# Top-8 experts: where the first two weight pieces are split, and which engine turns the choice to bf16

### What does this kernel compute?

```python
def _L1_ffn_ref(hidden_states, gate_w, w_gate, w_up, w_down):   # E = 32 experts, 96 wide
    probs = jax.nn.softmax(x @ gate_w, axis=-1)
    w, sel = jax.lax.top_k(probs, K)                            # K = 8
    w = w / jnp.sum(w, axis=-1, keepdims=True)
    ...
    pos = jnp.arange(P) - start[se]                             # place in the expert's queue
    slot = jnp.where(pos < C, se * C + pos, E * C)              # capacity C = 2 * (T*K // E)
    ...
    g = jnp.einsum('ech,ehi->eci', xg, w_gate)
    u = jnp.einsum('ech,ehi->eci', xg, w_up)
    y = jnp.einsum('eci,eih->ech', jax.nn.silu(g) * u, w_down).reshape(E * C, H)
    out = jnp.zeros((T + 1, H), x.dtype).at[t_slot].add(w_slot[:, None] * y)
```

### What was edited?

The two splits of pieces 0 and 1 leave the first block's GpSimd program and become the first two rounds of the second block's splitting loop; SyncE now waits in the first block for the two loads instead of copying the rows. The copy of `row_of` by DMA moves to the start of the second block. Piece i is loaded when piece i-2 is split, for every i from 2 on. TensorE waits for the splits before `up` of group 0 too. The choice's bf16 copy is made by ScalarE, behind its first two silus, instead of VectorE; and VectorE computes the weight from `rest` in one operation beside it, no longer from `chosen`.

```diff
--- before.py
+++ after.py
@@ -820,9 +820,8 @@
                 sp.dma_start(router[:, :, :], w.router.rearrange("(k p) e -> p k e", p=P)).then_inc(s.router_in, 16)
                 load_piece(sp, 0, s.even_in)
                 load_piece(sp, 1, s.odd_in)
-                sp.wait_ge(s.rows_step, 16)
-                sp.dma_start(row_of[E:2 * E, :].bitcast(F32), row_of[0:E, :].bitcast(F32)).then_inc(s.rows_copied, 16)
-                sp.wait_ge(s.rows_copied, 16)
+                sp.wait_ge(s.even_in, 16)
+                sp.wait_ge(s.odd_in, 16)
 
             @block.gpsimd
             def _(pool):
@@ -848,42 +847,37 @@
                                                      ALU.subtract))
                     step(ins)
                     step.settle()
-                for i in range(2):
-                    high, low = part_of(i)
-                    pool.wait_ge((s.even_in, s.odd_in)[i], 16)
-                    nc.gpsimd.tensor_copy(high, raw[:, i, :]).then_inc(s.piece_high, 1)
-                    pool.wait_ge(s.piece_high, i + 1)
-                    nc.gpsimd.tensor_tensor(low, raw[:, i, :], high, ALU.subtract)
 
         layer_norm(nc, sb, c, psum, x, normed, None, parts=tokens,
-                   aside=("router_in even_in odd_in piece_high rows_step rows_copied", first_pieces))
+                   aside=("router_in even_in odd_in rows_step", first_pieces))
 
         def unit(u):
             v, t = divmod(u, PER)
             g, n = divmod(v, NB)
             return v, g, n, t
 
-        with signals(nc, "even_in odd_in piece_high piece_ready dve_step logits_ready max_ready exp_ready "
-                         "chosen_ready count_ready weight_ready weight_turned weight_high weight_split up_ready "
+        with signals(nc, "even_in odd_in rows_copied piece_high piece_ready dve_step logits_ready max_ready exp_ready "
+                         "picked chosen_ready count_ready weight_ready weight_turned weight_high weight_split up_ready "
                          "silu_ready spread product_ready hidden_ready down_ready added") as s, nc.Block() as block:
             @block.sync
             def _(sp):
+                sp.dma_start(row_of[E:2 * E, :].bitcast(F32), row_of[0:E, :].bitcast(F32)).then_inc(s.rows_copied, 16)
                 for i in range(2, 3 * GROUPS):
-                    if i >= 4:
-                        sp.wait_ge(s.piece_ready, i - 3)
+                    sp.wait_ge(s.piece_ready, i - 1)
                     load_piece(sp, i, (s.even_in, s.odd_in)[i % 2])
                 sp.wait_ge(s.even_in, 16 * (3 * GROUPS // 2 - 1))
                 sp.wait_ge(s.odd_in, 16 * (3 * GROUPS // 2 - 1))
 
             @block.gpsimd
             def _(pool):
-                for i in range(2, 3 * GROUPS):
+                for i in range(3 * GROUPS):
                     high, low = part_of(i)
-                    pool.wait_ge((s.even_in, s.odd_in)[i % 2], 16 * (i // 2))
+                    if i >= 2:
+                        pool.wait_ge((s.even_in, s.odd_in)[i % 2], 16 * (i // 2))
                     if i // 3 >= 2:
                         pool.wait_ge(s.down_ready, NB * PER * (i // 3 - 1))
                     nc.gpsimd.tensor_copy(high, raw[:, i % 2, :]).then_inc(s.piece_high, 1)
-                    pool.wait_ge(s.piece_high, i - 1)
+                    pool.wait_ge(s.piece_high, i + 1)
                     nc.gpsimd.tensor_tensor(low, raw[:, i % 2, :], high, ALU.subtract).then_inc(s.piece_ready, 1)
 
             @block.tensor
@@ -900,8 +894,8 @@
 
                 def up(u):
                     v, g, n, t = unit(u)
-                    if t == 0 and n == 0 and g > 0:
-                        pe.wait_ge(s.piece_ready, 3 * g)
+                    if t == 0 and n == 0:
+                        pe.wait_ge(s.piece_ready, 3 * g + 2)
                     if u >= 2:
                         pe.wait_ge(s.product_ready, u - 1)
                     cols = slice(n * BANK, (n + 1) * BANK)
@@ -918,13 +912,14 @@
                     v, g, n, t = unit(u)
                     if u == 0:
                         pe.wait_ge(s.weight_split, 4)
+                        pe.wait_ge(s.rows_copied, 16)
                     nc.tensor.matmul(psum[:, 4 + u % 2, :], row_of[:, (g * PER + t) * P:(g * PER + t + 1) * P],
                                      weight_t[:, n * BANK:(n + 1) * BANK], start=True, stop=True).then_inc(s.spread, 1)
 
                 def down(u):
                     v, g, n, t = unit(u)
                     if t == 0 and n == 0:
-                        pe.wait_ge(s.piece_ready, 3 * g + 1)
+                        pe.wait_ge(s.piece_ready, 3 * g + 3)
                     pe.wait_ge(s.hidden_ready, u + 1)
                     if t == 0 and v >= 1:
                         pe.wait_ge(s.added, v)
@@ -974,6 +969,8 @@
                     nc.scalar.activation(silu[:, u % 2, :], psum[:, u % 2, :], ACT.Silu).then_inc(s.silu_ready, 1)
                 gate(0)
                 gate(1)
+                act.wait_ge(s.picked, 1)
+                nc.scalar.activation(chosen_b[:, :, :], chosen[:, :, :], ACT.Copy).then_inc(s.chosen_ready, 1)
                 for j in range(4):
                     act.wait_ge(s.weight_turned, j + 1)
                     nc.scalar.activation(weight_t[0:2 * E, j * BANK:(j + 1) * BANK], psum[0:2 * E, 4 + j, :], ACT.Copy)\
@@ -1004,10 +1001,9 @@
                     step(nc.vector.match_replace(rest[:, m, :], top[:, m, :], prob[:, m, :], -1.0))
                 step.settle()
                 step(nc.vector.reciprocal(total[:, :], total[:, :]))
-                step(nc.vector.tensor_scalar(chosen[:, :, :], rest[:, :, :], 0.0, None, ALU.is_lt))
-                step.settle()
-                nc.vector.tensor_copy(chosen_b[:, :, :], chosen[:, :, :]).then_inc(s.chosen_ready, 1)
-                step(nc.vector.tensor_tensor(weight[:, :, :], prob[:, :, :], chosen[:, :, :], ALU.mult))
+                nc.vector.tensor_scalar(chosen[:, :, :], rest[:, :, :], 0.0, None, ALU.is_lt).then_inc(s.picked, 1)
+                step(nc.vector.scalar_tensor_tensor(out=weight[:, :, :], in0=rest[:, :, :], scalar=0.0, in1=prob[:, :, :],
+                                                    op0=ALU.is_lt, op1=ALU.mult))
                 step.settle()
                 step(nc.vector.tensor_tensor(weight[:, :, :], weight[:, :, :],
                                              total[:, :, None].to_broadcast([P, TILES, E]), ALU.mult))
```

### What did one profiled run look like?

One profiled execution on the slowest core, in us unless ns is written; L12 is line 12 of the kernel. 1 busy time (PEld: TensorE's weight loads), 2 busy tenths in 40 slices (PEclk: granted clock), 3 DMA queues, 4 the chain that ended last, 5 costly groups with the idle time before them and its releaser, 6 DMA issues. The chain is left out here.

```text
span 4547.6 us, 60155 instructions
## 1 busy us (share of the span) xinstructions
PE 3674.5 (81%) x23213; PEld 3124.0 (69%) x23246; DVE 2612.6 (57%) x4877; ACT 1542.7 (34%) x2830; POOL 1006.0 (22%) x714
## 2 busy tenths in 40 slices
PE   4888888888888888867456574786899969959998
PEld 3888888888888888855222264675788856648887
DVE  3666666666666666653666744343566655536665
ACT  2444444444444444432433332122111114421111
POOL 2111111111111111122676524002211020040110
PEclk7999999999999999988777787796899979969999
DMA  2000000000000000022000033751100033310000
GB/s 75 25 22 25 25 25 25 25 25 25 25 25 25 25 25 25 2 73 81 2 0 0 14 99 85 182 134 40 42 22 8 1 99 99 85 60 1 22 8 19
DMA packets 125466, 185.04 MB, mean 41 GB/s; under 512 B 47456, under 2 KB 93952, under 8 KB 121024
## 3 DMA queue, kind: packets, MB, share of 16 engines
q1 hardware_dynamic: 122112, 172.81, 12.9%
q0 software_dynamic: 3072, 8.39, 0.6%
HBM read 132.72 MB, written 47.14 MB: 40 GB/s over the span
## 5 line engine op out<-in xcount | busy, mean ns | idle before, releaser
L3469 DVE SCALAR_TENSOR_TENSOR conv<-psum,w_conv,conv 128x511 f32<-128x511 f32 (+2 forms) x576 | 424.8, 747 | 170.9 <-ACT conv L3370 157.3
L974 ACT ACTIVATE silu<-psum 128x512 f32<-128x512 f32 x192 | 114.8, 598 | 764.1 <-PE psum L911 764.1
L3610 DVE COPY_PREDICATED inv_t<-below_t,psum 128x512 f32<-128x512 int8 x192 | 140.3, 731 | 306.2 <-PE psum L3313 305.2
L1208 PE MATMUL psum<-read,ident 128*128 128x512 f32 x256 | 179.3, 839 | 162.8 <-DVE read L1361 103.6
L1044 DVE TENSOR_TENSOR product<-silu,psum 128x512 f32<-128x512 f32 x192 | 131.8, 687 | 310.6 <-ACT silu L974 309.2
L1353 DVE TENSOR_TENSOR_SCAN state<-decay,drive 128x1024 f32<-128x1024 f32 x64 | 213.7, 3344 | 94.4 <-ACT decay L1273 87.6
L933 PE MATMUL psum<-downh,hiddenl 128*128 128x256 f32 x768 | 221.7, 289 | 25.0 <-DVE x L1034 16.4
L3370 ACT ACTIVATE conv<-psum,w_conv 128x512 f32<-128x512 f32 x192 | 130.9, 683 | 323.2 <-PE psum L3193 323.1
L1208 PEld LDWEIGHTS psum<-read,ident 128*128 128x128 f32 x256 | 60.2, 255 | 238.4 <-DVE read L1361 119.8
L1316 POOL TENSOR_TENSOR drive<-delta_x,b_row 128x1024 f32<-128x1024 f32 x64 | 199.6, 3125 | 91.9 <-ACT b_row L1257 91.6
L933 PE MATMUL psum<-downh,hiddenh 128*128 128x256 f32 x768 | 219.9, 286 | 0.0
(11 more groups left out here) (570 smaller groups left out, 10201.5 us busy)
## 6 DMA issues: line engine op xcount, KB each, us to landing
log_rows<-L_attn_a_rows SPq DMA_DIRECT2D x16, 1024.0 KB, 4.9
normed<-L_attn_a_rows SPq DMA_DIRECT2D x16, 1024.0 KB, 4.7
ks<-L_attn_a_stack_k SPq DMA_DIRECT2D x32, 448.0 KB, 7.2
raw<-L_ffn_experts SPq DMA_DIRECT2D x16, 768.0 KB, 4.4
L_attn_a_stack_k<-flat_k SPq DMA_DIRECT2D x24, 392.0 KB, 5.3
qs<-L_attn_a_stack_q SPq DMA_DIRECT2D x32, 280.0 KB, 5.8
qs<-L_attn_b_stack_q SPq DMA_DIRECT2D x32, 256.0 KB, 4.5
ks<-L_attn_b_stack_k SPq DMA_DIRECT2D x32, 256.0 KB, 4.8
```

The lines of the kernel that those rows point to most:

```text
L1208: mm = nc.tensor.matmul(psum[:, y_bank(b, k), :], c.ident[:, :], read[:, g % 3, k * BANK:(k + 1) * BANK], start=(n == 0), stop=(n == N - 1))
L3469: ins = nc.vector.scalar_tensor_tensor(out=conv[:, h % 2, u, back:SEQ], in0=psum[:, 4 + u % 2, 0:SEQ - back], scalar=w_conv[:, u % 3, TAPS ...
L3610: nc.vector.copy_predicated(inv_t[:, g, :, :], below_t[:, n:n + 1, :].to_broadcast([P, BATCH, P]), psum[:, 2 * g + 1, :].rearrange(bank4, ...
```

### How fast was the old version?

| what | value |
|---|---|
| time, median of 3 runs | 4551.7 us (4542.19 to 4553.47) |
| the profiled execution, its own time | 4549.45 us |
| its span in the profile | 4547.6 us |
| mean granted TensorE clock | 0.881 |
| TensorE matmul busy | 3674.5 us (81%) |
| VectorE busy | 2612.6 us (57%) |
| ScalarE busy | 1542.7 us (34%) |
| GpSimd busy | 1006.0 us (22%) |
| first call of the top-8 layer starts (router's load issued) | 3157.14 us |
| second call starts | 4026.86 us |
| ScalarE's silu of a 128x512 tile (L974), mean of 192 | 598 ns |

### What was expected?

The prediction took the kernel, where the change acts, to be bound by the end of the norm's block; 19.9 us from the splits plus 1 from the copy gives 21 us, so 4551.7 goes to about 4531 us, range 4521 to 4541.

### Did it help?

New time over old: 0.9949, so faster.

| what | before | after |
|---|---|---|
| time, median | 4550.79 us (6 runs, 4542.19 to 4561.84) | 4526.97 us (6 runs, 4522.6 to 4533.6) |
| the profiled execution, its own time | 4549.45 us | 4527.02 us |
| its span | 4547.6 us | 4524.9 us |
| mean granted TensorE clock | 0.881 | 0.885 |

The ratio of the times is 0.9949 with a 95% interval of 0.9933 to 0.9965. That is 16 to 30 us less; the medians differ by 23.8 us and the two spans by 22.7 us.

A forecast was written before the change was run, and what follows sets the result against it.

The forecast's parts named there:

- The norm's block ends 9.93 us earlier in a call: End of the norm's block: taking out GpSimd's splits of pieces 0 and 1 saves 9.93 us a call, 19.9 in two.
- The splits are hidden behind the router's products: Start of the second block: splits (9.9 us) run beside the router's products (about 13 us), so `up` should hardly wait.
- The idle time ahead of the router's products gets shorter, with no price for TensorE's clock there: Before the router's products: TensorE's 15.81 us idle time shrinks as the splits leave it; no clock cost there was counted.
- The following pieces come some 5 us later, and no consumer notices: Second block: later pieces come some 5 us later against its start, unnoticed by consumers since down(0) comes much later.
- The bf16 copy on ScalarE, with a stall of VectorE that may come back, gains 1 us in all, give or take 3: From choice to count: some 2 us gained where VectorE's copy was held, otherwise nothing; 1 us in all, give or take 3.
- The sum of 21 us: Whole kernel: 19.9 us from the splits plus 1 from the copy gives 21 us, so 4551.7 goes to about 4531.
- The strongest way to a slower kernel: VectorE's top-8 chain held longer, TensorE's loop clock upset: 15 us lost each call against 10 gained, about 4562; slower: 0.03.

### Why was the prediction right, and where a term was off?

The main cause of the 23.8 us (4550.79 to 4526.97 us) is the end of the norm's block. A block ends with its slowest engine; that was GpSimd, splitting two weight pieces that nobody needed before the router's products were done. With the splits out of it, and the DMA copy of `row_of` with them, the second block starts 9.93 and 9.91 us earlier after the call's first load. The kernel with this move alone took 4526.72 us against 4546.19, and the kernel with the move of the bf16 copy alone took 4547.78 against the same 4546.19.

- **The norm's block ends 9.93 us earlier in a call: right.** I had taken GpSimd's end of splitting less its end of preparation, and checked that VectorE's end lay before it. The traces give 9.93 and 9.91, and a handover between blocks of about the same length (from GpSimd's last end to TensorE's first weight load for the router it was 1.82 us, and is now 1.88). It takes the move of the row copy too: issued when GpSimd's preparation was done, it landed 3.6 us later in the kernel before, so by an estimate from that up to 3.6 us a call would have been lost with the splits moved and the copy left. That kernel was not run.
- **The splits are hidden behind the router's products: right.** These took 13.6 us (3177.28 to 3190.92), the two splits 9.9 us (3177.25 to 3187.16); `up` began 13.67 us after the block's start, as before.
- **The idle time ahead of the router's products gets shorter, with no price for TensorE's clock there: right, though the forecast only implied it.** With 6 us of idle time ahead of them in place of 16, TensorE had the lower of its two clocks, 1.2 GHz (granted 0.50), during the router's products in both kernels.
- **The following pieces come some 5 us later, and no consumer notices: right for the consumers, but this step left VectorE out.** No matmul waited for a piece. But VectorE was held by GpSimd's later work. In the kernel before, GpSimd had split the six pieces that fit 26.2 to 26.6 us after the block's start, and VectorE's two weight operations behind that ran free at 0.7 us each. In the changed kernel the sixth is done only after 30.5 to 30.7 us, and they took 1.9 and 3.8 us.
- **The bf16 copy on ScalarE, with a stall of VectorE that may come back, gains 1 us in all, give or take 3: mis-sized.** The calls' second blocks, up to the first product, became longer by 0.68 and 0.27 us, so the term is -0.9 us and not +1. Three things make it up. The shifted splits alone put `weight_two` 0.67 and 0.58 us later than before: there VectorE was held at the comparison, the copy and the weight. ScalarE's copy took 0.28 and 0.44 us of that back. The other 0.4 us lie behind `weight_two`, in transposes that TensorE ran at a lower granted clock (0.64 and 0.70 up to the first product, against 1.00 and 0.71 before). With the copy moved in the kernel before, `weight_two` came 0.6 and 1.0 us earlier, some of it because GpSimd held an operation ahead of the choice for less long, and the time stayed the same (4547.78 against 4546.19 us). So the copy's move is worth a microsecond or less, and no time shows it.
- **The sum of 21 us: inside the measured interval of 16 to 30 us, and near the median of 23.8 in part by luck.** The heads of the two calls, from the router's load to the first product, account for 18.9. One microsecond more lies in a loop and 2.7 in stages that the change doesn't touch; such stages take some us more or less from one execution to the next. So the 2.8 us between forecast and medians can't be put down to the change.
- **The strongest way to a slower kernel (the shifted splits hold VectorE longer, and TensorE's clock falls in the loops): its first half exists, its second doesn't.** Comparison, weight and scaling took 8.9 us in the second call (3.16, 1.94 and 3.79) where they need 1.7. In the kernel before, an operation of the same chain had been held as well (the copy took 3.52 us in the first call, the comparison 3.17 in the second), and TensorE's count runs beside the two weight operations. So `weight_two` came only 0.4 and 0.15 us later than before. The loops took 439.1 and 440.3 us for 440.2 in both calls before, at the same granted clock of 0.98.

That VectorE is held by GpSimd, and not slow by itself, was shown by making GpSimd wait until the weights were split. The comparison then took 0.36 us in place of 3.16, the weight 0.68 in place of 1.94, the scaling 0.69 in place of 3.79. The loads by DMA waited in that kernel too, but they are not the cause: in the kernel before, the scaling took 0.69 us with the DMA engines over half busy and GpSimd idle.

The Trainium skill, "SBUF — State Buffer", section "Who interferes with whom", says that VectorE's one-source operations in their two-port mode, and those with two inputs in SBUF when GpSimd reads SBUF, need a port pair shared with GpSimd, and that the one that comes second is blocked entirely until the first is through. The traces agree: an operation of one source that is held ends 0.28 us after GpSimd's, one with two inputs in SBUF 0.55 us after it, and VectorE's operations with an operand in PSUM (0.69 us) keep their duration beside it.

### What carries over to other kernels?

- Where a program is cut into blocks that end for all engines together, compare the engines' last ends. Work of the latest one that isn't needed at the block's end is worth its full length, up to the next engine's end, if the following block has a stretch that hides it. Look at the DMAs as well: here the row copy would have been the next to end last.
- When work of GpSimd is shifted in time, look at what VectorE does at the new place and at the old one; a free stretch of VectorE may have rested on GpSimd being done by then.
- Holding GpSimd back until a chain of VectorE is through made the calls' heads 11.2 us shorter, some of it by a higher granted clock in the count, and cost 7.8 us in the loops behind them. Most of that stall was moved, not removed: look first for slack on VectorE at the place where GpSimd's work will go.

### What did the runs show of the hardware beyond what was expected?

GpSimd is held in its turn, and which of the two is held goes by which started first. The subtraction of `upl` in the changed kernel's second call has VectorE's comparison waiting inside it and takes 3.42 us, as it does alone. The next one, of `downl`, starts at 4062.18 while VectorE's weight operation, held until then, is still running to 4062.64; it takes 3.74. It is so in all five traces: a subtraction took 3.74 to 3.95 us where a VectorE operation with two inputs in SBUF was under way at its start, and 3.42 to 3.51 otherwise. A cast took 1.92 to 1.96 us in the same case, 1.54 to 1.68 behind a held VectorE operation of one source, and 1.45 to 1.47 otherwise.

A reduction by VectorE with one input in SBUF was not held:

```profile
4050.76 0.69 DVE L990 TENSOR_REDUCE negmax<-logits 128x16 f32<-128x512 f32 x1
4051.48 0.76 DVE L992 TENSOR_TENSOR logits<-logits,negmax 128x512 f32<-128x512 f32 x1
```

This is the changed kernel's second call; GpSimd's cast runs from 4050.23 to 4051.70. The reduction passes it at 0.69 us, its usual duration. The subtraction behind it has two inputs in SBUF; it ends at 4052.24, 0.54 us after the cast, as the held ones do.

TensorE's clock made a difference between calls with the same work. The sixteen transposes of the weights took 3.60 us in the changed kernel's second call (granted clock 0.70 over 4067.85 to 4073.46, so partly at 1.2 GHz), but 1.94 us in the first call of the kernel before, where the stretch from 3221.50 to 3225.90 had 1.00, or 2.4 GHz. TensorE had been idle for 4.3 us ahead of the count in the one and for 6.2 us in the other, so the longer idle time doesn't go with the lower clock. Why it was low in one and not in the other stays open.
